# Modulation products with the weights stationary, and the order of the first chunk's preparation, in an AdaLN block of attention and feed-forward

## The chip, the cores and the metric

The kernel runs on one core of a Trainium2 chip. The core has five engines with their own instruction streams: TensorE (PE, matrix products; its weight loads are shown apart as PEld), VectorE (DVE), ScalarE (ACT), GpSimd (POOL) and SyncE (SP), which here issues all the DMAs. They work side by side and wait for each other on semaphores. The metric is the device time of one execution in microseconds (us). The kernel before takes 2703.71 us, the median of three runs (2703.3 to 2704.29).

## The reference

```python
mod = (silu(c) @ wmod).reshape(8, 6, 1, 512)          # c 8x512, wmod 512x3072
sa, ca, ga, sb, cb, gb = (mod[:, i] for i in range(6))
ga, gb = (2*(g >= 0) - 1) * maximum(abs(g), 0.25)      # for each of the two
h = layernorm(x) * (1 + ca) + sa                       # x 8x1024x512
x = x + ga * attention(h)          # 4 heads of 128, rotary on half of a head, causal softmax
h = layernorm(x) * (1 + cb) + sb
x = x + gb * (relu(h @ W1 + b1) @ W2 + b2)             # 512 -> 2048 -> 512
```

All is float32. So that TensorE can run its fast float32 format and still be exact, most operands are split into a high and a low part, and a product is three matmuls: high by high, low by high, high by low (the helper `three`, L349 to L351).

## The kernel before, in words

The work has four long stages: the projections to q, k and v; attention with its output product; the first product of the feed-forward part; the second. This change touches the start-up and the projections alone.

The 8x1024 tokens are cut into 16 chunks of 512. A chunk n passes through this chain. Its rows are loaded (`xn`), DVE makes mean and variance of each (`statistics`, L1308 and L1310), POOL makes 1/std (`deviation`, L1641 and L1643), SP stores both to DRAM (`store_stats`, L394, four small DMAs) and loads them back, spread over all partitions (`load_stats`, L401). The chunk is also loaded transposed (`xt`); DVE subtracts the mean (`centre`, L1317), POOL multiplies by 1/std (`scale`, L1648), ACT applies the modulation and makes the high part (`normalised`, L970 and L973), DVE makes the low part (`hT_low`, L1321). Then PE computes 12 blocks of 12 matmuls (`project`): E and O blocks (the rotary halves), S blocks (the rest of q and k) and V blocks. E0, O0, S0 and S1 use the columns of wq, V the columns of wv, and E1, O1 (blocks 6 and 7), S2 and S3 those of wk. The preparation of chunk n+1 runs beside the blocks of chunk n. A block's result goes through one of four PSUM banks to a stage in SBUF, and from there to DRAM (L411 for q and k, L418 for v); one of six q/k stages is free again when its DMA has landed.

The weights are loaded by `load_weights(j)` (j = 0, 1, 2 for wq, wk, wv; L433), ACT makes their high part (`weights_high`, L960), and the low part is made by DVE for wq and wk (`weights_low`, L1270) and by POOL for wv (L1741). The first V block of chunk 0 (block 2) waits for the low part of wv, and block 6 for that of wk.

The modulation silu(c) @ wmod is made in three pieces of 1024 columns, all in plain float32. `modulation(j)` on PE (L723) takes silu(c), 128x8, as the stationary operand and streams 512 columns of wmod, 8 matmuls in all; the result is 8x1024 with the batch on the partitions. ACT copies it to SBUF (L955), PE turns it into columns by 8 transposes (`turn_modulation`, L736), and DVE makes the columns that other steps use (L1279 on). Piece 0 is made at the start, ahead of chunk 0. Piece 1 stands on PE behind the blocks of chunk 1 and its turn behind block 1 of chunk 2; piece 2 behind chunk 4, its turn in chunk 5.

The order on every engine is the order in which the code is written. ACT's start is: high part of wq, copy of the modulation's rows, four pairs of `normalised`, high part of wk, then of wv. DVE's is: `centre` four times, low part of wq, modulation columns, `hT_low` four times, low part of wk, statistics of chunk 1. POOL's is: `deviation(0)`, `scale` four times, low part of wv, `deviation(1)`.

## Time and profile before

| | |
|---|---|
| median of three runs | 2703.71 us |
| the profiled execution's own time | 2702.61 us |
| its span, first to last instruction | 2700.8 us |
| PE busy | 2620.2 us (97%) |
| DVE, ACT, POOL busy | 1656.9, 1235.5, 1199.8 us |

PE is busy nearly throughout but for the first 89 us and some waits at the borders of the stages. The slices of the page show the first fortieth (67 us) with PE at 4 tenths. Since DVE, ACT and POOL are busy for less than two thirds of the span, what they do costs time only where PE waits for it.

### The profile page before, as it was taken

To read this page: it belongs to the slowest core of one execution; us is meant where nothing else is said; L and a number is where in the kernel's file an instruction comes from. 1 tells how busy PE (TensorE), PEld (TensorE's weight loads), DVE (VectorE), ACT (ScalarE), POOL (GpSimd) and SP (SyncE) were. 2 spreads that over 40 slices of the span, in tenths; PEclk is the share of its full clock that TensorE was granted. 3 is DMA by queue.
4 is the path that set the end of the run, shared out by engine and by line. 5 is a ranking of instruction groups with operands and counts; after the bars stand their busy time and mean duration, and the time that the engine had idled before them with its cause. 6 is when DMAs were issued, how large, how long until landed. Compare 5 with 4: busy or idle time off the path is not lost.

```text
span 2700.8 us, 34519 instructions
## 1 busy us (share of the span) xinstructions
PE 2620.2 (97%) x12424; PEld 2176.0 (81%) x12424; DVE 1656.9 (61%) x2855; ACT 1235.5 (46%) x2248; POOL 1199.8 (44%) x786
## 2 busy tenths in 40 slices
PE   4999999998999999999889999999999999999999
PEld 2687888877888888888777888888888888888887
DVE  3454555437777777777665544454435776677776
ACT  2233333337666666666433333333333544444443
POOL 3343334448777777777355544554442021011110
PEclk8999999999999999999999999999999999999999
DMA  6887878733333333333256555654565777767775
GB/s 182 225 200 142 179 186 183 170 127 95 114 114 118 117 114 118 114 111 109 90 199 213 185 183 200 214 186 173 212 237 215 274 255 258 251 233 249 254 255 172
DMA packets 260826, 488.08 MB, mean 181 GB/s; under 512 B 45600, under 2 KB 82720, under 8 KB 260656
## 3 DMA queue, kind: packets, MB, share of 16 engines
q1 hardware_dynamic: 260656, 485.89, 57.7%
q8 instruction: 98, 1.61, 0.3%
q14 instruction: 72, 0.59, 0.1%
HBM read 284.35 MB, written 201.46 MB: 180 GB/s over the span
## 4 chain that ended last, share of the span: by engine, by line
PE 83%; DVE 6%; DMA 4%; ACT 3%; issue 3%; POOL 1%; SPq 1%; ACTq 0%; DVEq 0%; POOLq 0%
PE banks L349 26%; PE banks L351 26%; PE banks L350 26%; PE banks L804 4%; ACT probs L1031 1%; DMA operand<-a_operands 1%; DVE x_res L1391 1%; DVE pT_lo L1373 1%; DMA ln_stats<-mean_rstd 1%; DVE operand_lo L1498 1%; DVE x_group L1456 1%; PE banks L723 1%; DVE h2T_lo L1464 0%; DMA qk_rows<-qk_stage 0%; DVE x_out L1520 0%
## 5 line engine op out<-in xcount | busy, mean ns | idle before, releaser
L1672 POOL TENSOR_SCALAR probs<-probs,inv_sum 128x384 f32<-128x384 f32 (+5 forms) x256 | 387.9, 1524 | 202.8 <-DVE inv_sum L1360 201.0
L1148 ACT ACTIVATE operand_hi<-operand 128x512 fp32r<-128x512 f32 x448 | 279.8, 631 | 311.2 <-PE banks L351 268.8
L1498 DVE TENSOR_TENSOR operand_lo<-operand,operand_hi 128x512 fp32r<-128x512 f32 x448 | 314.6, 722 | 172.8 <-ACT operand_hi L1148 169.9
L349 PE MATMUL banks<-h2T_hi,w_hi 128*128 128x512 f32 x1024 | 400.0, 391 | 8.9 <-DVE h2T_lo L1464 5.0
L351 PE MATMUL banks<-h2T_hi,w_lo 128*128 128x512 f32 x1024 | 400.6, 391 | 0.0
L350 PE MATMUL banks<-h2T_lo,w_hi 128*128 128x512 f32 x1024 | 400.1, 391 | 0.0
L349 PE MATMUL banks<-operand_hi,w_combo_hi 128*128 128x512 f32 x896 | 349.0, 389 | 2.5 <-DVE operand_lo L1498 2.4
L350 PE MATMUL banks<-operand_lo,w_combo_hi 128*128 128x512 f32 x896 | 348.6, 389 | 0.0
L351 PE MATMUL banks<-operand_hi,w_combo_lo 128*128 128x512 f32 x896 | 348.6, 389 | 0.0
L1125 ACT ACTIVATE a_stage<-banks,b_columns 128x512 f32<-128x512 f32 x256 | 173.1, 683 | 261.0 <-PE banks L351 247.6
L1731 POOL TENSOR_SCALAR x_out<-x_out,mod_columns 128x1024 f32<-128x1024 f32 x32 | 62.0, 1957 | 451.5 <-DMA x_out<-x1T 451.5
L1373 DVE TENSOR_TENSOR pT_lo<-banks,pT_hi 128x512 fp32r<-128x512 f32 (+3 forms) x384 | 211.4, 551 | 74.4 <-ACT pT_hi L1040 74.1
L1031 ACT ACTIVATE probs<-banks,neg_max 128x128 f32<-128x128 f32 (+7 forms) x256 | 189.9, 742 | 106.6 <-DVE neg_max L1353 106.5
L349 PEld LDWEIGHTS banks<-h2T_hi,w_hi 128*128 128x128 f32 x1024 | 192.9, 188 | 52.0 <-DVE h2T_lo L1464 5.9
L350 PEld LDWEIGHTS banks<-h2T_lo,w_hi 128*128 128x128 f32 x1024 | 192.8, 188 | 40.8
L351 PEld LDWEIGHTS banks<-h2T_hi,w_lo 128*128 128x128 f32 x1024 | 192.8, 188 | 40.5
L1353 DVE CUSTOM_DVE_ANT_0 banks<-banks,mask 128x128 f32<-128x128 f32 (+7 forms) x256 | 194.0, 758 | 49.0 <-PE banks L351 49.0
L1040 ACT ACTIVATE pT_hi<-banks 128x512 fp32r<-128x512 f32 (+3 forms) x384 | 185.4, 492 | 84.1 <-PE banks L804 84.0
L349 PE MATMUL banks<-hT_hi,wqk_hi 128*128 128x512 f32 x512 | 201.1, 393 | 17.3 <-DVE hT_lo L1321 13.8
L351 PE MATMUL banks<-hT_hi,wqk_lo 128*128 128x512 f32 x512 | 200.4, 391 | 0.0
L350 PE MATMUL banks<-hT_lo,wqk_hi 128*128 128x512 f32 x512 | 200.3, 391 | 0.0
L349 PEld LDWEIGHTS banks<-operand_hi,w_combo_hi 128*128 128x128 f32 x896 | 168.2, 188 | 38.9 <-DVE operand_lo L1498 3.2
(142 smaller groups left out, 5470.2 us busy)
## 6 DMA issues: line engine op xcount, KB each, us to landing
operand<-a_operands SPq DMA_DIRECT2D x224, 512.0 KB, 5.0
a_operands<-a_stage SPq DMA_DIRECT2D x64, 1024.0 KB, 4.8
a_operands<-a_stage SPq DMA_DIRECT2D x64, 768.0 KB, 4.0
qk_rows<-qk_stage SPq DMA_DIRECT2D x128, 256.0 KB, 4.2
xn<-in_x SPq DMA_DIRECT2D x16, 1024.0 KB, 5.9
xt<-in_xT SPq DMA_DIRECT2D x16, 1024.0 KB, 8.1
v_rows<-v_stage SPq DMA_DIRECT2D x64, 256.0 KB, 4.0
x_res<-in_xT SPq DMA_DIRECT2D x64, 256.0 KB, 2.5
```

The costliest lines, as they stand in the source:

```text
L349: pe.matmul(out, a_hi, b_hi, start=start, stop=False)
L350: pe.matmul(out, a_hi, b_lo, start=False, stop=False)
L351: return pe.matmul(out, a_lo, b_hi, start=False, stop=stop)
L804: ins = pe.transpose(pT_ps[c % 2][:, o:o + P], probs[:, col:col + P], ident[:])
L1031: act.activation(in_halves(probs[:, p_column(i):p_column(i + 1)], i), score_halves(s_ps[n % 2], i), ACT.Exp, bias=neg_max[:, par, i:i + 1] ...
L1040: act.activation(pT_hi[:, c % TURNED, c0:], pT_ps[c % 2][:, c0:], ACT.Copy).then_inc(pT_hi_done, 1)
L1125: act.activation(a_stage[:, n % 2, tile, :], a_ps[(4 * n + q) % 4], ACT.Relu, bias=b1_cols[:, block:block + 1]).then_inc(relu_done, 1)
L1148: act.activation(op_hi[step % RINGS][:], operand[r % 4][:, step % 2, :], ACT.Copy).then_inc(op_hi_done, 1)
L1353: dve.tensor_tensor_reduce(out=s, in0=s, in1=in_halves(mask[:, (NT - 1 - i) * P:], i), scale=-1.0, scalar=-3.0 * MASKED, op0=ALU.add, op1= ...
L1373: dve.tensor_tensor(pT_lo[:, c % TURNED, c0:], pT_ps[c % 2][:, c0:], pT_hi[:, c % TURNED, c0:].bitcast(F32), ALU.subtract).then_inc(pT_lo_ ...
L1498: dve.tensor_tensor(op_lo[step % RINGS][:], operand[step // 2 % 4][:, step % 2, :], op_hi[step % RINGS][:].bitcast(F32), ALU.subtract).the ...
L1672: pool.tensor_scalar(p, p, inv_sum[:, g % 2, i:i + 1], None, ALU.mult).then_inc(norm_done, 1)
```

## The change

It has five parts.

1. Modulation: the stationary operand is now a 128x128 block of wmod and the streamed one is silu(c), 8 columns. The result stands on the partitions as columns at once, in the bank where the transposes put it before. There are 32 matmuls for a piece in place of 8. ACT's copy and PE's eight transposes go, and DVE's column step waits for the matmuls directly.
2. In chunk 0 the scaling by 1/std is done by DVE (`first_scale`), right behind each `centre`, and no longer by POOL; DVE's modulation columns stand behind the second of these pairs.
3. Low parts: DVE makes those of wq (now between `hT_low` 1 and 2) and wv, POOL that of wk. ACT makes the high part of wv ahead of that of wk.
4. SP loads the rows of chunk 1 ahead of the weights wv and wk, and wv ahead of wk.
5. PE's waits follow: block 2 of chunk 0 waits for DVE's second low part, block 6 for POOL's.

```diff
--- before.py
+++ after.py
@@ -198,7 +198,6 @@
         wv_lo = placed("wv_lo", PLACE["wv_lo"], [P, KB, D], F32R)
         weight_stage = placed("weight_stage", PLACE["weight_stage"], [P, 3, KB, D])
         wmod = [placed("wmod0", PLACE["wmod0"], [P, KB, 2 * D]), placed("wmod1", PLACE["wmod1"], [P, KB, 2 * D])]
-        rows = [placed("mod_rows0", PLACE["rows0"], [B, 2, D]), placed("mod_rows1", PLACE["rows1"], [B, 2, D])]
         hT_hi = [placed(f"hT{j}_hi", PLACE[f"hT{j}"], [P, KB, CW], F32R) for j in range(2)]
         hT_lo = [placed(f"hT{j}_lo", PLACE[f"hT{j}"] + 8, [P, KB, CW], F32R) for j in range(2)]
         xt = placed("xt", PLACE["xt"], [P, 2, KB, CW])
@@ -261,7 +260,7 @@
             return scratches[f if f < 2 else 2 + f % 2]
 
         ring = [bank(4 + j) for j in range(4)]
-        mod_ps, mod_cols_ps = bank(0, 2), bank(2)
+        mod_cols_ps = bank(2)
         s_ps = [bank(0, 2), bank(2, 2)]
         pT_ps = [bank(4), bank(5)]
         o_ps = [bank(6), bank(7)]
@@ -286,8 +285,7 @@
         silu_steps = sem("silu_steps")
         silu_exp = sem("silu_exp_done")
         silu_done = sem("silu_done")
-        mod_multiplied, mod_copied = sem("mod_multiplied"), sem("mod_rows_copied")
-        mod_turned, mod_done = sem("mod_turned"), sem("mod_columns_done")
+        mod_multiplied, mod_done = sem("mod_multiplied"), sem("mod_columns_done")
         gate_steps = sem("gate_steps")
         mask_cleared = sem("mask_cleared")
         weights_hi, weights_lo, weights_lo_pool = sem("weights_hi"), sem("weights_lo"), sem("weights_lo_pool")
@@ -424,7 +422,7 @@
                     sp.wait_ge(weights_lo, 2)
                     sp.wait_ge(weights_lo_pool, 1)
                 if j == 2:
-                    sp.wait_ge(mod_turned, 2)
+                    sp.wait_ge(mod_multiplied, 2)
                 for kb in range(KB):
                     sp.dma_start(wmod[j > 0][:, kb, :], t["wmod"][kb * P:(kb + 1) * P, 2 * j * D:2 * (j + 1) * D]
                                  ).then_inc(wmod_in[j], 16)
@@ -576,11 +574,11 @@
             store_stats(0)
             load_weights(0)
             load_stats(0)
+            load_xn(1)
+            load_weights(2)
             load_weights(1)
-            load_weights(2)
             sp.dma_start(cos[:], t["cos"]).then_inc(tables_in, 16)
             sp.dma_start(sin[:], t["sin"]).then_inc(tables_in, 16)
-            load_xn(1)
             load_xt(1)
             load_xn(2)
             sp.wait_ge(mask_cleared, 1)
@@ -718,23 +716,16 @@
                 pe.wait_ge(wmod_in[j], 16 * KB)
                 if j == 0:
                     pe.wait_ge(silu_done, 1)
-                for r in range(2):
-                    for kb in range(KB):
-                        ins = pe.matmul(mod_ps[0:B, r * D:(r + 1) * D], silu[:, kb, :], wmod[j > 0][:, kb, r * D:(r + 1) * D],
-                                        start=kb == 0, stop=kb == KB - 1)
-                ins.then_inc(mod_multiplied, 1)
-
-            def turn_modulation(j):
-                pe.wait_ge(mod_copied, j + 1)
-                if j == 0:
-                    pe.wait_ge(ident_in, 16)
-                if j > 0:
+                else:
                     pe.wait_ge(mod_done, j)
                 for r in range(2):
                     for m in range(KB):
                         c = (r * KB + m) * B
-                        ins = pe.transpose(mod_cols_ps[:, c:c + B], rows[j > 0][:, r, m * P:(m + 1) * P], ident[0:B, 0:B])
-                ins.then_inc(mod_turned, 1)
+                        cols = slice(r * D + m * P, r * D + (m + 1) * P)
+                        for kb in range(KB):
+                            ins = pe.matmul(mod_cols_ps[:, c:c + B], wmod[j > 0][:, kb, cols], silu[:, kb, :],
+                                            start=kb == 0, stop=kb == KB - 1)
+                ins.then_inc(mod_multiplied, 1)
 
             def project(n, s):
                 kind, j = BLOCKS[s]
@@ -745,9 +736,9 @@
                     if n == 0:
                         pe.wait_ge(weights_lo, 1)
                 if n == 0 and s == 2:
+                    pe.wait_ge(weights_lo, 2)
+                if n == 0 and s == 6:
                     pe.wait_ge(weights_lo_pool, 1)
-                if n == 0 and s == 6:
-                    pe.wait_ge(weights_lo, 2)
                 if index >= 4:
                     m, s4 = divmod(index - 4, len(BLOCKS))
                     kind4, j4 = BLOCKS[s4]
@@ -789,6 +780,8 @@
 
             def turn_probs(c):
                 g, group, j = chunk_of(c)
+                if c == 0:
+                    pe.wait_ge(ident_in, 16)
                 if j == 0 and group == 0:
                     pe.wait_ge(norm_done, NT * g + 4)
                 if j == 0 and group == 1:
@@ -891,14 +884,11 @@
                     output(u, h, o_ps[bank_], 2 * (g - 1) + 1 if bank_ == 1 else 2 * (g - 1), u if u > 8 * (B - 1) else u - 1)
 
             modulation(0)
-            turn_modulation(0)
             for n in range(CHUNKS):
                 for s in range(len(BLOCKS)):
                     project(n, s)
                     if n == CHUNKS - 1:
                         row(s - 2)
-                    if n in (2, 5) and s == 1:
-                        turn_modulation(1 if n == 2 else 2)
                 if n in (1, 4):
                     modulation(1 if n == 1 else 2)
 
@@ -948,12 +938,6 @@
 
         @block.scalar
         def _(act):
-            def modulation(j):
-                act.wait_ge(mod_multiplied, j + 1)
-                if j > 1:
-                    act.wait_ge(mod_turned, j)
-                act.activation(rows[j > 0][:].rearrange("b r d -> b (r d)"), mod_ps[0:B, :], ACT.Copy).then_inc(mod_copied, 1)
-
             def weights_high(j):
                 hi = wv_hi[:] if j == 2 else wqk_hi[:, :, j * D:(j + 1) * D]
                 act.wait_ge(weights_in[j], 16)
@@ -993,7 +977,7 @@
             def q_high(g):
                 act.wait_ge(q_in, 48 * (g + 1))
                 if g == 0:
-                    act.wait_ge(mod_turned, 3)
+                    act.wait_ge(mod_multiplied, 3)
                 if g == 1:
                     act.wait_ge(bn_done, TILES * CHUNKS)
                 if g >= 2:
@@ -1152,11 +1136,10 @@
             act.wait_ge(half_set, 2)
             act.activation(mean_of[:], fill[:], ACT.Copy).then_inc(mean_made, 1)
             weights_high(0)
-            modulation(0)
             for kb in range(KB):
                 normalised(0, kb)
+            weights_high(2)
             weights_high(1)
-            weights_high(2)
             for n in range(CHUNKS):
                 for s in range(len(BLOCKS)):
                     block_copied(n, s)
@@ -1170,8 +1153,6 @@
                         normalised(n + 1, s - 5)
                     if n == CHUNKS - 1:
                         slot_work(s - 2)
-                if n in (1, 4):
-                    modulation(1 if n == 1 else 2)
 
             for slot in range(10, LAST_SLOT + 1):
                 slot_work(slot)
@@ -1264,15 +1245,19 @@
 
         @block.vector
         def _(dve):
-            def weights_low(j):
-                cols = slice(j * D, (j + 1) * D)
-                dve.wait_ge(weights_hi, j + 1)
-                dve.scalar_tensor_tensor(out=wqk_lo[:, :, cols], in0=weight_stage[:, j], scalar=1.0 / DH if j == 0 else 1.0,
-                                         in1=wqk_hi[:, :, cols].bitcast(F32), op0=ALU.mult, op1=ALU.subtract
+            def query_low():
+                dve.wait_ge(weights_hi, 1)
+                dve.scalar_tensor_tensor(out=wqk_lo[:, :, 0:D], in0=weight_stage[:, 0], scalar=1.0 / DH,
+                                         in1=wqk_hi[:, :, 0:D].bitcast(F32), op0=ALU.mult, op1=ALU.subtract
                                          ).then_inc(weights_lo, 1)
 
+            def value_low():
+                dve.wait_ge(weights_hi, 2)
+                dve.tensor_tensor(wv_lo[:].rearrange("p k d -> p (k d)"), weight_stage[:, 2].rearrange("p k d -> p (k d)"),
+                                  wv_hi[:].rearrange("p k d -> p (k d)").bitcast(F32), ALU.subtract).then_inc(weights_lo, 1)
+
             def modulation(j):
-                dve.wait_ge(mod_turned, j + 1)
+                dve.wait_ge(mod_multiplied, j + 1)
                 raw = mod_cols_ps[:, 0:2 * KB * B].rearrange("p (r m b) -> p r m b", r=2, m=KB)
                 first, second = 2 * j, 2 * j + 1
                 if j == 0:
@@ -1315,6 +1300,11 @@
                     dve.wait_ge(xt_in[n % 2], 16 * (n // 2 + 1))
                 x = xt[:, n % 2, kb, :]
                 dve.tensor_tensor(x, x, mr[:, n % 2, 0, :], ALU.subtract).then_inc(centred, 1)
+
+            def first_scale(kb):
+                dve.wait_ge(centred, kb + 1)
+                x = xt[:, 0, kb, :]
+                dve.tensor_tensor(x, x, mr[:, 0, 1, :], ALU.mult).then_inc(scaled, 1)
 
             def hT_low(n, kb):
                 dve.wait_ge(hT_hi_done, n * KB + kb + 1)
@@ -1530,11 +1520,15 @@
                 statistics(0, i)
             for kb in range(KB):
                 centre(0, kb)
-            weights_low(0)
-            modulation(0)
-            for kb in range(KB):
+                first_scale(kb)
+                if kb == 1:
+                    modulation(0)
+            for kb in range(2):
                 hT_low(0, kb)
-            weights_low(1)
+            query_low()
+            for kb in range(2, KB):
+                hT_low(0, kb)
+            value_low()
             for i in range(TILES):
                 statistics(1, i)
             for n in range(CHUNKS):
@@ -1735,11 +1729,9 @@
             pool.memset(mask[:, 0:(NT - 1) * P], 0.0).then_inc(mask_cleared, 1)
             pool.wait_ge(half_set, 2)
             deviation(0)
-            for kb in range(KB):
-                scale(0, kb)
             pool.wait_ge(weights_hi, 3)
-            pool.tensor_tensor(wv_lo[:].rearrange("p k d -> p (k d)"), weight_stage[:, 2].rearrange("p k d -> p (k d)"),
-                               wv_hi[:].rearrange("p k d -> p (k d)").bitcast(F32), ALU.subtract).then_inc(weights_lo_pool, 1)
+            pool.tensor_tensor(wqk_lo[:, :, D:2 * D], weight_stage[:, 1], wqk_hi[:, :, D:2 * D].bitcast(F32), ALU.subtract
+                               ).then_inc(weights_lo_pool, 1)
             deviation(1)
             for n in range(CHUNKS):
                 for s in range(len(BLOCKS)):
```

The start of DVE's order, before (`xt` is the transposed chunk, `wqk_lo` the low part of wq or wk, `mod_columns` the modulation):

```order
L1317 TENSOR_TENSOR xt<-xt,mean_rstd_rows 128x512 [waits xt0_loaded,mean_rstd_rows0_loaded]
L1317 TENSOR_TENSOR xt<-xt,mean_rstd_rows 128x512 x3
L1270 SCALAR_TENSOR_TENSOR wqk_lo<-weight_stage,wqk_hi 128x4x512 [waits weights_hi]
L1279 COPY mod_columns<-banks 128x32 [waits mod_turned]
L1280 TENSOR_SCALAR mod_columns<-banks 128x32
L1321 TENSOR_TENSOR hT_lo<-xt,hT_hi 128x512 [waits hT_hi_done] x4
L1270 SCALAR_TENSOR_TENSOR wqk_lo<-weight_stage,wqk_hi 128x4x512 [waits weights_hi]
```

and in the changed kernel:

```order
L1302 TENSOR_TENSOR xt<-xt,mean_rstd_rows 128x512 [waits xt0_loaded,mean_rstd_rows0_loaded]
L1307 TENSOR_TENSOR xt<-xt,mean_rstd_rows 128x512 [waits x_centred]
L1302 TENSOR_TENSOR xt<-xt,mean_rstd_rows 128x512
L1307 TENSOR_TENSOR xt<-xt,mean_rstd_rows 128x512 [waits x_centred]
L1264 COPY mod_columns<-banks 128x32 [waits mod_multiplied]
L1265 TENSOR_SCALAR mod_columns<-banks 128x32
L1302 TENSOR_TENSOR xt<-xt,mean_rstd_rows 128x512
L1307 TENSOR_TENSOR xt<-xt,mean_rstd_rows 128x512 [waits x_centred]
L1302 TENSOR_TENSOR xt<-xt,mean_rstd_rows 128x512
L1307 TENSOR_TENSOR xt<-xt,mean_rstd_rows 128x512 [waits x_centred]
L1311 TENSOR_TENSOR hT_lo<-xt,hT_hi 128x512 [waits hT_hi_done] x2
L1250 SCALAR_TENSOR_TENSOR wqk_lo<-weight_stage,wqk_hi 128x4x512 [waits weights_hi]
```

Four multiplications have come in and the modulation's columns have moved ahead of half of the chunk; the first low part of the weights has moved between the second and the third `hT_low`, and the second one is now that of wv.

The start of PE's order, before (`wmod_73` is piece 0 of wmod, `mod_rows_75` ACT's copy):

```order
L723 MATMUL banks<-wmod_73,silu 8x512 [waits silu_done,wmod0_loaded]
L723 MATMUL banks<-wmod_73,silu 8x512 x7
L736 MATMUL banks<-ident,mod_rows_75 128x8 [waits ident_loaded,mod_rows_copied]
L736 MATMUL banks<-ident,mod_rows_75 128x8 x7
L349 MATMUL banks<-hT_hi,wqk_hi 128x512 [waits weights_lo,hT_lo_done]
```

and in the changed kernel:

```order
L726 MATMUL banks<-silu,wmod_73 128x8 [waits silu_done,wmod0_loaded]
L726 MATMUL banks<-silu,wmod_73 128x8 x31
L347 MATMUL banks<-hT_hi,wqk_hi 128x512 [waits weights_lo,hT_lo_done]
L348 MATMUL banks<-hT_lo,wqk_hi 128x512
L349 MATMUL banks<-hT_hi,wqk_lo 128x512
```

The transposes with their wait for ACT's copy are gone, and 32 matmuls with 8 streamed columns stand in place of 8 with 512.

ACT's start from the high part of wq on, before:

```order
L960 ACTIVATE wqk_hi<-weight_stage 128x4x512 [waits weights0_loaded]
L955 ACTIVATE mod_rows_75<-banks 8x1024 [waits mod_multiplied]
L970 ACTIVATE xt<-xt,mod_columns 128x512 [waits x_scaled,mod_columns_done]
L973 ACTIVATE hT_hi<-xt 128x512 [waits h_done]
L970 ACTIVATE xt<-xt,mod_columns 128x512 [waits x_scaled]
...
L973 ACTIVATE hT_hi<-xt 128x512 [waits h_done]
L960 ACTIVATE wqk_hi<-weight_stage 128x4x512 [waits weights1_loaded]
L960 ACTIVATE wv_hi<-weight_stage 128x2048 [waits weights2_loaded]
```

and in the changed kernel:

```order
L944 ACTIVATE wqk_hi<-weight_stage 128x4x512 [waits weights0_loaded]
L954 ACTIVATE xt<-xt,mod_columns 128x512 [waits x_scaled,mod_columns_done]
L957 ACTIVATE hT_hi<-xt 128x512 [waits h_done]
L954 ACTIVATE xt<-xt,mod_columns 128x512 [waits x_scaled]
...
L957 ACTIVATE hT_hi<-xt 128x512 [waits h_done]
L944 ACTIVATE wv_hi<-weight_stage 128x2048 [waits weights2_loaded]
L944 ACTIVATE wqk_hi<-weight_stage 128x4x512 [waits weights1_loaded]
```

The copy of the modulation's rows is gone, and the last two lines have changed places.

## Rows read from the trace of the kernel before

**Rows 1.** Stretches: us, busy (count) of PE, PEld, DVE, ACT, POOL, clock, DMA.
```profile
0.00:89.00 89.00, 47.43 (x180) 32.58 (x180) 39.21 (x59) 22.62 (x29) 31.03 (x26) 0.88 0.72 191
89.00:560.00 471.00, 470.84 (x2047) 379.94 (x2048) 225.77 (x334) 150.25 (x231) 186.77 (x140) 1.00 0.79 179
```

**Rows 2.** Waits over the span: who waited for whom, us in total, times, longest.
```profile
PE banks L349 <- DVE hT_lo L1321: 13.8, 3, 11.9
...
PE banks L349 <- ACT qk_stage L991: 3.5, 1, 3.5
...
PE banks L349 <- POOL wv_lo L1741: 0.7, 1, 0.7
```

**Rows 3.** The chain that ended last, first 120 us: start, us, what.
```profile
39.84 0.82 ACT xt L970
...
47.22 1.81 ACT wv_hi L960
...
49.09 4.91 POOL wv_lo L1741
...
55.36 0.37 SPq L394
...
56.80 9.16 DMA ln_stats<-mean_rstd
...
76.10 12.39 DMA qk_rows<-qk_stage
```

**Rows 4.** Timeline of DVE: start, us, engine, line, operation, out<-in, count.
```profile
31.71 4.63 DVE L1317 TENSOR_TENSOR xt<-xt,mean_rstd_rows 128x512 f32<-128x512 f32 x4 [17.92 <-DMA mean_rstd_rows<-ln_stats]
36.26 3.35 DVE L1270 SCALAR_TENSOR_TENSOR wqk_lo<-weight_stage,wqk_hi 128x2048 fp32r<-128x2048 f32 x1
...
39.63 0.17 DVE L1280 TENSOR_SCALAR mod_columns<-banks 128x32 f32<-128x32 f32 x1
...
45.45 0.69 DVE L1321 TENSOR_TENSOR hT_lo<-xt,hT_hi 128x512 fp32r<-128x512 f32 x1 [0.67 <-ACT hT_hi L973]
47.25 2.29 DVE L1270 SCALAR_TENSOR_TENSOR wqk_lo<-weight_stage,wqk_hi 128x2048 fp32r<-128x2048 f32 x1 [1.11 <-ACT wqk_hi L960]
...
70.95 1.29 DVE L1317 TENSOR_TENSOR xt<-xt,mean_rstd_rows 128x512 f32<-128x512 f32 x2 [12.62 <-DMA mean_rstd_rows<-ln_stats]
```

**Rows 5.** Timeline of ACT, chunk 0.
```profile
41.22 0.80 ACT L970 ACTIVATE xt<-xt,mod_columns 128x512 f32<-128x512 f32 x1
```

**Rows 6.** Timeline of PE around piece 1 of the modulation and its turn.
```profile
120.61 0.39 PE L351 MATMUL banks<-wv_hi,hT_lo 128*128 128x512 f32 x1
...
127.89 0.50 PE L349 MATMUL banks<-hT_hi,wqk_hi 128*128 128x512 f32 x1
...
133.24 0.39 PE L351 MATMUL banks<-hT_hi,wqk_lo 128*128 128x512 f32 x1
...
134.14 0.50 PE L349 MATMUL banks<-wv_hi,hT_hi 128*128 128x512 f32 x1
```

**Rows 7.** Timeline of PEld, the eight transposes of piece 1.
```profile
133.56 0.56 PEld L736 LDWEIGHTS banks<-ident,mod_rows 8*128 8x128 f32 x8 [0.35 <-issue]
```

**Rows 8.** Timeline of PE, attention: split matmuls with 128 streamed columns.
```profile
604.83 0.27 PE L350 MATMUL banks<-k,q 128*128 128x128 f32 x1
604.94 0.28 PE L351 MATMUL banks<-k,q 128*128 128x128 f32 x1
```

**Rows 9.** Line L723: weight loads of 8 columns, ns min/median/max.
```profile
L723 PEld LDWEIGHTS banks<-wmod,silu x48: 86/90/137, 15.2 to 232.9; 128*8 128x8 f32 x48
```

**Rows 10.** Three slices of 1 us around a wait of PE, columns as in rows 1.
```profile
85.00:86.00 1.00, 0.70 (x4) 0.24 (x2) 0.00 (x0) 0.00 (x0) 0.00 (x0) 1.00 0.68 55
90.00:91.00 1.00, 1.00 (x5) 0.76 (x4) 0.00 (x0) 0.09 (x1) 0.00 (x0) 0.65 0.94 219
93.00:94.00 1.00, 1.00 (x4) 0.77 (x3) 0.24 (x1) 0.00 (x0) 0.00 (x0) 0.65 1.11 401
```

**Rows 11.** DMA issues of the first 70 us: count, KB each, median us to landing.
```profile
weight_stage<-in_wqkv SPq DMA_DIRECT2D x3, 1024.0 KB, 10.4
```

## The prediction, on record before the run

> **What bounds the kernel now.** I read the stretches first. From 89 to 560 us PE is busy 470.84 of 471.00 us at a clock of 1.00, while no other engine reaches half [rows 1]: in the projections every microsecond that PE works more or less is a microsecond of the end. In the first 89 us PE is busy for 47.43 only [rows 1]; there the preparation sets the pace. The waits say where [rows 2]: 11.9 us for the first `hT_low`, 0.7 us for the low part of wv, 3.5 us for a q/k stage. The chain of waits joins them [rows 3]: ACT's first `normalised` at 39.84, the high part of wv at 47.22, POOL's low part of wv from 49.09 to 54.00, then `deviation(1)`, the statistics' stores from 55.36, their landing 9.16 us after 56.80, the reload, and the store of a q/k stage from 76.10 that lands at 88.49. What is late on this chain at 54 us is late at 89 us, and from there PE works without a gap. So two sums matter: by how much the chain moves at 54 us, and how much work on PE the modulation costs after 89 us (pieces 1 and 2; piece 0 lies ahead of the chain).
>
> **Term 1, the start of chunk 0.** DVE begins `centre` at 31.71, when the spread statistics land [rows 4]. SP's order up to their load is as before, so I keep that time. The four took 4.63 us, 1.16 each, beside POOL's scaling; two with POOL at rest took 1.29, so 0.60 each and 0.69 for one alone [rows 4]. In the changed kernel POOL is idle there. Centre and scale alternate, and each scale waits for its centre: 0.73 us for that step (0.69 and a semaphore, estimated at 0.04), 0.60 where the next doesn't wait. Scale 1 ends at 31.71 + 0.73 + 0.60 + 0.73 + 0.69 = 34.46, and the two column steps end about 0.2 us later, at 34.63; before, the second ran from 39.63 to 39.80 [rows 4]. ACT starts `normalised` 0.04 us behind it as before, at 34.67 in place of 39.84: 5.17 us earlier. The low part of wq (3.35 us, [rows 4]) no longer stands ahead of it, nor does ACT's copy. Scales 2 and 3 end near 36.0 and 37.3; ACT, at 1.38 us a pair (39.84 to 41.22, [rows 3, 5]), asks for them at 37.4 and 38.8, so they are hidden under it.
>
> ACT's sequence from there is as long as before (the two high parts only change places), so the last one ends at 49.02 - 5.17 = 43.85. Before, that was wv and POOL followed at 49.09; now it is wk, and POOL starts its low part at 43.92. With 4.91 us as before [rows 3] it ends at 48.83 in place of 54.00. `deviation(1)` needs the statistics of chunk 1 too: DVE does `hT_low` 0 and 1 until 38.5, the low part of wq in 2.29 (the unhindered one, [rows 4]) until 40.7, `hT_low` 2 and 3 until 41.95, the low part of wv until 44.4, and four statistics of 0.8 us until 47.7. That is 1.1 us ahead of POOL. The chain moves by -5.1.
>
> Here DVE's low part of wv and POOL's of wk overlap from 43.9 to 44.4. Before, the same two engines overlapped from 49.09 to 49.54 (47.25 + 2.29, [rows 4]), and the 4.91 us hold whatever that cost, so I add nothing. The Trainium skill, page "SBUF — State Buffer", section "Who interferes with whom", has it that a VectorE instruction with two SBUF inputs and a GpSimd instruction that reads SBUF lock each other out for a whole instruction. Its rule speaks against a low part on DVE while POOL works; by it POOL would wait until 44.4 and then need about 4.5 us, the same end. The rule agrees with DVE's slowed rows in the trace.
>
> PE itself starts at 42.0 in place of 46.20 (`hT_low` 3 ended at 46.14, [rows 4]), 4.2 us earlier, and block 2 no longer waits 0.7 us [rows 2]; it reaches the end of chunk 0 about 4.9 us earlier and finds chunk 1 ready 5.1 us earlier. Both fit the chain, which decides. All later DMAs on the chain keep their order, so I carry -5.1 to 89 us. Bounds: -4.4 (POOL fully held up) and -5.4.
>
> The load order costs nothing if the weights are there in time: ACT asks for wv at 40.1 and wk at 42.0. The three loads took 10.4 us in the median [rows 11]; those of wk and wv were issued from 25.8 on, so the later one was there at about 37; 1 MB more ahead of it, at some 380 GB/s 2.8 us, makes 39.9. Cover: 2 us.
>
> **Term 2, pieces 1 and 2 on PE.** Before: the last projection matmul is issued at 120.61 and takes 0.23 of PE's time, so the block ends at 120.84; chunk 2 starts at 127.89: 7.05 us. The turn: 133.47 to 134.14, 0.67 us. Each restart costs 0.11 us more in its first matmul. Sum 7.94 for a piece [rows 6]. Now: 32 float32 matmuls. The 8 before show as 16 weight loads each time (48 in all for three pieces, [rows 9]), so 32 become 64 loads, each followed by 8 columns. The trace has no plain float32 load of 128 columns. From below: the transposes' loads of 128 columns follow at (0.56 - 0.14) / 7 = 0.06 us [rows 7], so 3.8 us. The nearest: split matmuls with 128 streamed columns follow at 0.11 us [rows 8], where 128 columns alone would need about 0.06, so the load sets it: 64 x 0.11 = 7.0. From above: a load of 0.22 would give 14.1; a load of 8 columns takes 90 ns against 86 at best [rows 9], which leaves little room for so steep a price per column. I take 0.11, and 0.3 us for gaps at either end: 7.3 in place of 7.94, -0.6 for each of two pieces, -1.2. Piece 0 runs from 15.2 at no more than 0.22 for each load (half clock), so until 29.3, hidden under the wait to 34.4. ACT's copies 1 and 2 go from an engine with time to spare: nothing.
>
> **Sum.** -5.1 - 1.2 = -6.3 against the profiled execution's 2702.6 (span 2700.8 and 1.8 around it): 2696.3. The median lies 1.1 higher, which gives 2697.4.
>
> **Rivals.**
> *The clock falls in pieces 1 and 2.* PE now streams 8 columns in about 0.11 us and is otherwise loading weights. If this counts as rest, the clock falls. After the wait at 85.5 us the clock fell at 90.30, 4.8 us after the last matmul, and stayed at 1.2 GHz until 93.70, 3.4 us [rows 10]. Priced by that: after 4.8 us 43 of 64 loads are done, the other 21 take 0.22 in place of 0.11, +2.3, and the next 3.4 us run at half speed, +1.7: +4.0 for a piece, +8.0 in all. 2697.4 + 8.0 = 2705.4, slower than before. It decides from a clock lost for over 6.3 us of work in the two together. Bounds: nothing, and +17.4 if both pieces run wholly at half speed. For it: PE streams nothing for most of each 0.11 us. Against it: before the fall in rows 10 PE did nothing at all, and here it is never idle. The Trainium skill, page "TensorE: Matmul & The Clock Gate", section "What's actually happening", says the gate follows how busy the PE array has been lately; whether loading weights is being busy it does not say. Were it not, the rival's 2705.4 holds; were it, the forecast. No row of this trace decides.
> *The float32 load of 128 columns costs 0.22 us.* Pieces 1 and 2 take 14.4 us each, +12.9 in all; piece 0 at half clock takes 28 us, ends at 43.4, and the chain is 3.9 later than before: 2720. It starts to hurt at the front from 0.30 us a load at 1.2 GHz. Rows 9 speak against it.
> *The front gives less*, by a wait for weights that land behind chunk 1's rows, or since a later DMA of the chain takes as long in absolute time: -3 in place of -5.1, 2699.5.
>
> **How the numbers follow.** Forecast 0.50, clock 0.38, dear loads 0.06, smaller front 0.06. The forecast's own range is 2696.0 to 2699.0. To hold eight in ten the range must take in most of the clock's case: 2695.8 to 2707.0. A change under 0.2% (5.4 us) can't be told from none: the border is 2698.3. The forecast lies below it with four of five of its chance (0.40), the clock's case with a little (0.02): faster 0.42. Slower than 2709.1 are the dear loads and the clock's upper end: 0.09. Same: 0.49.
>
> **What the profile will show.** Right: ACT's first `normalised` near 34.7, PE's first projection near 42.0, POOL's low part of wk ending near 48.8, PE without a gap from about 84 us, loads of a piece 0.11 us apart, and a clock of 1.00 through pieces 1 and 2 and behind them. Wrong: a clock of 0.50 in or behind a piece; a piece longer than 8 us; ACT waiting for a weight load at 40 or 42 us; or the wait for a q/k stage ending later than 85 us, which would say that the DMAs did not move with the chain.

## The result, and the profile after

The changed kernel takes 2707.91 us (median of 12 runs, 2704.55 to 2711.26), the kernel before 2703.2 us beside it (12 runs, 2699.35 to 2706.26). The ratio is 1.0019 with a 95% interval of 1.0011 to 1.0026: a little slower, where the forecast was 2697.4 and the range ended at 2707.0. The profiled execution took 2710.95 us, with a span of 2708.8 us.

| place | before | after | difference |
|---|---|---|---|
| first `centre` of chunk 0 (landing of the statistics) | 31.71 | 32.60 | +0.9 |
| PE's first projection | 46.20 | 42.85 | -3.4 |
| POOL starts its low part | 49.09 | 44.83 | -4.3 |
| PE goes on after the wait for the q/k stage | 89.16 | 85.03 | -4.1 |
| first v matmul of chunk 2 (behind piece 1) | 134.14 | 135.78 | +1.6 |
| first v matmul of chunk 5 (behind piece 2) | 240.08 | 245.73 | +5.7 |
| first score matmul | 573.22 | 578.74 | +5.5 |

So some 4 us are won by 89 us, and 9.8 us are lost again on PE around the two pieces. The first half in rows: DVE's timeline after the change (columns as in [rows 4]),

```profile
32.60 0.69 DVE L1302 TENSOR_TENSOR xt<-xt,mean_rstd_rows 128x512 f32<-128x512 f32 x1 [18.46 <-DMA mean_rstd_rows<-ln_stats]
33.32 0.69 DVE L1307 TENSOR_TENSOR xt<-xt,mean_rstd_rows 128x512 f32<-128x512 f32 x1
...
35.36 0.18 DVE L1265 TENSOR_SCALAR mod_columns<-banks 128x32 f32<-128x32 f32 x1
```

then ACT,

```profile
35.58 0.81 ACT L954 ACTIVATE xt<-xt,mod_columns 128x512 f32<-128x512 f32 x1 [2.37 <-DVE mod_columns L1265]
```

and the chain of waits, which answers to [rows 3] place by place:

```profile
41.15 1.80 ACT wv_hi L944
...
44.83 4.89 POOL wqk_lo L1733
...
51.07 0.37 SPq L392
...
52.51 9.85 DMA ln_stats<-mean_rstd
...
72.49 11.87 DMA qk_rows<-qk_stage
```

The links are the same as before, each about 4 us earlier, and the gain reaches PE:

```profile
85.03 0.65 PE L347 MATMUL banks<-hT_hi,wqk_hi 128*128 128x512 f32 x1 [3.06 <-ACT qk_stage L975]
```

The second half is PE's timeline around piece 1, to be read against [rows 6]. Each of the 32 plain float32 matmuls of a piece shows as two records, each with a weight load of its own, so a piece is 64 loads (`x64`):

```profile
116.68 11.21 PE L726 MATMUL banks<-silu,wmod 128*128 128x8 f32 x64
127.74 0.77 PE L347 MATMUL banks<-hT_hi,wqk_hi 128*128 128x512 f32 x1
128.31 0.63 PE L348 MATMUL banks<-hT_lo,wqk_hi 128*128 128x512 f32 x1
...
132.58 0.60 PE L349 MATMUL banks<-hT_hi,wqk_lo 128*128 128x512 f32 x1
133.01 0.41 PE L347 MATMUL banks<-hT_hi,wqk_hi 128*128 128x512 f32 x1
```

The piece holds PE for 127.74 - 116.68 = 11.06 us, and the 12 matmuls behind it follow each other at 0.43 us in place of 0.23. The stretches name the reason (columns as in [rows 1], the clock third from the end):

```profile
118.00:119.00 1.00, 1.00 (x11) 1.00 (x10) 0.00 (x0) 0.00 (x0) 0.00 (x0) 1.00 0.51 145
119.00:120.00 1.00, 1.00 (x8) 1.00 (x8) 0.00 (x0) 0.00 (x0) 0.00 (x0) 0.68 1.28 226
120.00:121.00 1.00, 1.00 (x6) 1.00 (x6) 0.00 (x0) 0.00 (x0) 0.00 (x0) 0.50 0.77 209
...
132.00:133.00 1.00, 1.00 (x3) 0.72 (x3) 0.00 (x0) 0.00 (x0) 0.00 (x0) 0.50 0.00 0
133.00:134.00 1.00, 1.00 (x6) 0.81 (x5) 0.72 (x2) 0.00 (x0) 0.00 (x0) 0.99 0.00 0
```

PE is busy throughout, and yet its clock falls to 0.50, 1.2 GHz, 2.7 us into the piece, and rises 13.7 us later, behind twelve matmuls of the next block. Piece 2 does the same:

```profile
228.27 10.26 PE L726 MATMUL banks<-silu,wmod 128*128 128x8 f32 x64
238.37 0.77 PE L347 MATMUL banks<-hT_hi,wqk_hi 128*128 128x512 f32 x1
```

It takes 10.10 us, and the first nine matmuls behind it are slow. From 89 to 560 us the mean clock is now 0.97 (1.00 before, [rows 1]):

```profile
89.00:560.00 471.00, 471.00 (x2094) 393.18 (x2093) 224.92 (x333) 144.00 (x222) 184.27 (x139) 0.97 0.80 174
```

### The profile page after: what moved, and what is told of

The parts are those of the page before. It is cut to its first block, busy times and chain, and to the rows that moved or that the text cites. A ratio compares the mean times of both kernels' runs of the same rounds, so it can differ in the third digit from the quotient of the medians.

```text
span 2708.8 us, 34754 instructions
## 1 busy us (share of the span) xinstructions
PE 2633.9 (97%) x12544; PEld 2208.4 (82%) x12544; DVE 1660.1 (61%) x2859; ACT 1232.0 (45%) x2245; POOL 1190.7 (44%) x782
## 4 chain that ended last, share of the span: by engine, by line
PE 83%; DVE 6%; DMA 4%; ACT 3%; issue 2%; POOL 1%; SPq 1%; ACTq 0%; DVEq 0%; POOLq 0%
PE banks L347 26%; PE banks L349 26%; PE banks L348 26%; PE banks L797 4%; ACT probs L1015 1%; DMA operand<-a_operands 1%; DVE x_res L1381 1%; DVE pT_lo L1363 1%; PE banks L726 1%; DMA ln_stats<-mean_rstd 1%; DVE operand_lo L1488 1%; DVE h2T_lo L1454 0%; DMA qk_rows<-qk_stage 0%; DVE x_out L1510 0%; DMA a_operands<-a_stage 0%
```

## The experiments

Two theories stood against each other. *The clock*: a row of weight loads with 8 streamed columns between them lets the clock fall, and that is the whole loss; the start's gain is real. *The piece itself*: 64 loads are dear, or the restart is, at any clock. Ratios are to the kernel before, run alternately with each, with 95% intervals; its own median was 2699.5 to 2701.07 us in these runs, so the absolute times below are not to be set against 2703.2. The name in brackets is the one by which the expectations call a kernel. The diffs show the lines that matter; `...` stands for lines left out.

**The new start, old modulation after chunk 1 (e1_front).** Pieces 1 and 2 go back to 8 matmuls with silu stationary, ACT's copy and the turn; piece 0 and the rest stay as in the changed kernel.

```diff
                 if n in (1, 4):
-                    modulation(1 if n == 1 else 2)
+                    modulation_rows(1 if n == 1 else 2)
...
+                    if n in (2, 5) and s == 1:
+                        turn_modulation(1 if n == 2 else 2)
...
```

> The changed kernel with pieces 1 and 2 of the modulation in their old form (silu(c) stationary, 512 columns of wmod streamed, ACT's copy, eight transposes); piece 0 and the whole start stay changed. Theory A (the start gains, and the clock that falls in pieces 1 and 2 takes it back with more): clock 1.00 from 116 to 135 us and from 227 to 245 us, a piece 7 us and its turn 0.7 us as before, and 4 to 5 us less than the kernel before: near 2698.7 us where that is 2703.2. Theory B (the gain of the start is lost on the way, whatever the modulation does): no difference from the kernel before, 2703.

2696.44 us, ratio 0.9988 (0.998 to 0.9997). The clock is back:

```profile
115.00:140.00 25.00, 25.00 (x101) 15.96 (x100) 7.52 (x19) 3.72 (x6) 6.56 (x6) 1.00 0.65 119
```

The first v matmul of chunk 5 comes at 234.33, 5.75 us before its old place, and the first score matmul at 567.48, 5.74 before. The start alone is a gain; the ratio's 3 us, with their interval, are a weaker witness of its size than the trace.

**The new modulation, old start (e2_mod).** The kernel before with the modulation as changed (PE's 32 matmuls in place of 8, no copy by ACT, no turn), and nothing else.

```diff
-                        ins = pe.transpose(mod_cols_ps[:, c:c + B], rows[j > 0][:, r, m * P:(m + 1) * P], ident[0:B, 0:B])
+                        for kb in range(KB):
+                            ins = pe.matmul(mod_cols_ps[:, c:c + B], wmod[j > 0][:, kb, cols], silu[:, kb, :],
+                                            start=kb == 0, stop=kb == KB - 1)
...
```

> The kernel before with the new modulation alone, in all three pieces (wmod stationary, no copy, no transposes); the start is as before. Theory A: pieces 1 and 2 cost 5.8 and 4.0 us more than before, as in the changed kernel's trace against the block that follows; sum +9.8, near 2713 us, with a clock of 0.50 in the second half of both pieces and in the matmuls behind them. Theory B: the modulation costs what the count of loads at 0.11 us says, 0.6 us less a piece, near 2702 us.

2711.89 us (5 runs), ratio 1.0045 (1.0033 to 1.0058). Piece 1 takes 130.12 - 119.09 = 11.03 us, and the clock goes the same way:

```profile
119.09 11.17 PE L726 MATMUL banks<-silu,wmod 128*128 128x8 f32 x64
130.12 0.77 PE L347 MATMUL banks<-hT_hi,wqk_hi 128*128 128x512 f32 x1
```

```profile
119.00:123.00 4.00, 4.00 (x33) 3.96 (x31) 0.00 (x0) 0.60 (x1) 0.00 (x0) 0.85 0.97 303
123.00:134.00 11.00, 11.00 (x44) 10.23 (x44) 0.00 (x0) 0.00 (x0) 0.00 (x0) 0.50 0.48 175
```

The modulation alone costs 12 us (0.45%), more than the changed kernel loses. Here the clock stayed at 1.00 after the q/k wait, where in the changed kernel it fell (matmuls 0.43 us apart from 85.03 to 88.67); that is why the two are 2.4 us apart at the start of piece 1 (116.68 and 119.09) and not the 5 us of POOL's low part.

**64 streamed columns (e3_wide).** The same 64 loads, but each followed by silu eight times over. Only the first 8 of the 64 results are read.

```diff
-                            ins = pe.matmul(mod_cols_ps[:, c:c + B], wmod[j > 0][:, kb, cols], silu[:, kb, :],
+                            ins = pe.matmul(mod_cols_ps[:, c:c + B * WIDE].rearrange("p (x b) -> p x b", x=WIDE),
+                                            wmod[j > 0][:, kb, cols], silu[:, kb:kb + 1, :].to_broadcast([P, WIDE, B]),
...
```

> The changed kernel, with silu(c) streamed 8 times over in each of its small matmuls (64 columns in place of 8, of which the first 8 results are used); loads, their number and order are the same. Theory A (too little is streamed): the loads still follow at about 0.11 us, since 64 columns need less than that, the clock stays at 1.00 or falls later, pieces 1 and 2 take 7.1 us; near 2697.5 us. Theory C (it is the 64 loads of 128 columns in themselves that bring the clock down, whatever is streamed between them): the clock falls as in the changed kernel, near 2708 us.

2694.01 us, ratio 0.9975 (0.9966 to 0.9984). PE and the stretch around piece 1:

```profile
116.28 7.25 PE L727 MATMUL banks<-silu,wmod 128*128 128x64 f32 x64
123.34 0.48 PE L348 MATMUL banks<-hT_hi,wqk_hi 128*128 128x512 f32 x1
```

```profile
116.00:130.00 14.00, 14.00 (x95) 12.79 (x95) 2.96 (x6) 0.60 (x1) 0.00 (x0) 1.00 0.50 171
```

Eight times the streamed work makes the piece 4.0 us shorter: 7.06 us, 0.11 us a load, with the clock at 1.00. The loads, their number and their order are the same, so at this length of row the streamed columns decide whether the clock stays, and the clock is the loss. By 240 us this kernel is 11.7 us ahead of the changed one (234.03 against 245.73, chunk 5); the two ratios differ by 0.44%, 11.9 us. The theory of a dear piece falls.

What 64 columns do not do shows in piece 0, which PE begins after 15 us of rest:

```profile
15.71 13.91 PE L727 MATMUL banks<-silu,wmod 128*128 128x64 f32 x64 [15.71 <-DMA wmod<-in_wmod]
```

That is 0.217 us a load to the end, half the pace of piece 1, and 8 columns do no better (13.82 us in the changed kernel). In the kernel before, piece 0 streamed 512 columns a matmul, and its loads, 0.85 us apart at first, were 0.43 apart from 19.01 on, 3.9 us after its start. So 64 columns kept the full pace for 7.06 us where PE had it, and did not bring it up in 13.9 us where PE had it not; no run shows whether they would keep it through a longer row. (The profile's clock reads 1.00 in those first microseconds of the changed kernel and of this one, which the pace contradicts; from 85 us on clock and pace agree.)

**Eight loads at a time (e4_spread).** Pieces 1 and 2 with 8 columns again, as eight groups of 8 loads behind blocks 4 to 11 of chunks 1 and 4.

```diff
-                if n in (1, 4):
-                    modulation(1 if n == 1 else 2)
+                    if n in (1, 4) and s >= 4:
+                        modulation(1 if n == 1 else 2, [s - 4])
...
```

> The changed kernel, with pieces 1 and 2 cut into eight groups of four small matmuls (8 loads), one behind each of the blocks 4 to 11 of chunks 1 and 4. Theory A: between the groups the projections stream, the clock stays at 1.00; a group costs 0.9 us and a restart 0.2, so a piece 8.8 us against 7.94 of the kernel before; near 2700.4 us. Theory C (loads bring the clock down): 64 loads still stand there, and the clock falls somewhere in chunks 1 and 4; above 2703.

2696.14 us, ratio 0.9979 (0.9969 to 0.9988).

```profile
95.54 0.95 PE L727 MATMUL banks<-silu,wmod 128*128 128x8 f32 x8
96.35 0.49 PE L347 MATMUL banks<-wv_hi,hT_hi 128*128 128x512 f32 x1
```

A group takes 0.81 us and the clock is 1.00 from 75 to 250 us, through both pieces. Three blocks with their groups take 11.02 us (96.35 to 107.37) in place of 8.16, so a group costs 0.95 with its restart and a piece 7.6, less than the 8.8 that I expected; the clock held behind the q/k wait too. So 8 columns are no harm in themselves; an unbroken row of such loads is.

**The modulation with 64 columns on the old start (e8_mod_wide).** The kernel of the second experiment with the edit of the third.

> e2_mod (the kernel before with the new modulation alone) with silu(c) streamed 8 times over, 64 columns. Theory A: clock 1.00 through both pieces, each 7.1 us and no turn, 0.8 us less than before a piece: ratio to the kernel before 0.9994, and the start's gain absent. Rival (the new form of the modulation also shortens the start, since piece 0 needs no turn): 1 us or more below that.

2696.82 us, ratio 0.9989 (0.998 to 0.9998). PE's first projection and POOL's low part come 14.49 and 17.38 us after the landing, exactly as in the kernel before: a piece 0 without its turn gives the start nothing. That fills the table:

| | old modulation for pieces 1, 2 | 8 columns | 64 columns |
|---|---|---|---|
| old start | 1 | 1.0045 | 0.9989 |
| new start | 0.9988 | 1.0019 | 0.9975 |

Down each column the new start gives 0.12 to 0.26%, 3 to 7 us. Along each row the change from 64 to 8 columns costs 0.44 and 0.56%, 12 and 15 us.

**What in the start gives the gain.** Three parts were undone one by one on the kernel with 64 columns; these diffs are against it. First the scaling of chunk 0 back on POOL (e6_pool):

```diff
                 centre(0, kb)
-                first_scale(kb)
...
+            for kb in range(KB):
+                scale(0, kb)
```

> e3_wide with the scaling of chunk 0 back on POOL (beside DVE's centring), all else as there. Theory A (the scaling's place gives part of the start's gain): four scalings at 2.06 us end 8.3 us after the first centring began to end, near 41 us, so ACT's fourth pair, the high parts and POOL's low part of wk come 1.5 to 2 us later, and the end with them: ratio to the kernel before about 0.998. Rival (the modulation columns' earlier place alone gives all): as e3_wide, 0.9975, with PE's first projection at the same time.

2694.0 us, ratio 0.9977 (0.9968 to 0.9986), no different from 0.9975. POOL's timeline:

```profile
32.28 6.67 POOL L1643 TENSOR_TENSOR xt<-xt,mean_rstd_rows 128x512 f32<-128x512 f32 x4 [16.91 <-DVE xt L1304]
44.14 5.43 POOL L1736 TENSOR_TENSOR wqk_lo<-weight_stage,wqk_hi 128x2048 fp32r<-128x2048 f32 x1 [5.19 <-ACT wqk_hi L946]
```

Counted from the landing (31.52 here), POOL starts its low part after 12.62 us, against 12.23 in the changed kernel. The scaling takes 1.67 us a tile there, less than I had expected, and ACT at 1.4 us a pair hardly has to wait. The low part itself is 0.5 us longer than the 4.89 of the changed kernel, and DVE's low part of wv says why:

```profile
42.83 2.28 DVE L1258 TENSOR_TENSOR wv_lo<-weight_stage,wv_hi 128x2048 fp32r<-128x2048 f32 x1
```

POOL starts 0.97 us before this ends (42.83 + 2.28 = 45.11); in the changed kernel the overlap was 0.44 us (42.98 + 2.29 = 45.27 against 44.83). Without the overlap the two low parts are 4.46 and 4.45 us, that of the kernel before is 4.46 too (4.91 less 0.45, [rows 3, 4]), and DVE's is as long as alone. So these rows come out as if POOL stood still until DVE's instruction was done, which is what the prediction worked out for this place (about 4.5 us behind it).

Then the order of the weights (e7_order), with the makers of the two low parts and PE's waits to match:

```diff
-            load_xn(1)
-            load_weights(2)
             load_weights(1)
+            load_weights(2)
...
-            weights_high(2)
             weights_high(1)
+            weights_high(2)
...
```

> e3_wide with the order of the loads and of the second and third low parts as in the kernel before (rows of chunk 1 behind the weights; ACT wk before wv; DVE makes wk's low part, POOL wv's; PE's waits to match). Theory: POOL's piece ends as early as now, near 49.7 us, and PE comes to block 2 at 50.9 us, so this part of the change is worth nothing: ratio as e3_wide, 0.9975. Rival: block 2 waits again by some 0.5 us or more and the chain carries it on: 0.1 to 1 us over e3_wide.

2693.02 us, ratio 0.9977 (0.9968 to 0.9987). POOL's low part of wv ends as PE comes to it, and the wait of [rows 2] is all but gone with this order too:

```profile
44.68 4.92 POOL L1735 TENSOR_TENSOR wv_lo<-weight_stage,wv_hi 128x2048 fp32r<-128x2048 f32 x1 [29.26 <-ACT wv_hi L946]
```

```profile
49.65 0.50 PE L348 MATMUL banks<-wv_hi,hT_hi 128*128 128x512 f32 x1
```

Last the two column steps of DVE (e9_cols_late), put behind all centring and scaling and the low part of wq, with the scaling still on DVE:

```diff
                 first_scale(kb)
-                if kb == 1:
-                    modulation(0)
-            for kb in range(2):
-                hT_low(0, kb)
             query_low()
-            for kb in range(2, KB):
+            modulation(0)
+            for kb in range(KB):
                 hT_low(0, kb)
```

> e3_wide with DVE's two column steps of piece 0 back behind all four pairs of centre and scale and behind the low part of wq, as in the kernel before; the low part of wq stands ahead of all four low parts of the chunk. Theory (the columns' place on DVE is the start's gain): ACT's first pair begins some 7.9 us after the statistics land, against 8.1 in the kernel before and 3.0 in e3_wide; PE's first projection and POOL's third low part come 4 to 5 us later than in e3_wide, and the ratio to the kernel before is that of e8_mod_wide, 0.9989. Rival (the other parts carry some of it): below 0.998.

2697.86 us, ratio 0.999 (0.9982 to 0.9999); the old start with this modulation had 0.9989. ACT waits for the columns again,

```profile
40.99 0.81 ACT L956 ACTIVATE xt<-xt,mod_columns 128x512 f32<-128x512 f32 x1 [7.21 <-DVE mod_columns L1267]
```

7.84 us after the landing (33.15) in place of 2.98. The opposite test (e10_cols_only) moves these steps alone ahead in the old start, with 64 columns:

```diff
                 centre(0, kb)
+                if kb == 1:
+                    modulation(0)
             weights_low(0)
-            modulation(0)
```

> e8_mod_wide (start as in the kernel before, new modulation with 64 streamed columns) with one edit: DVE's two column steps of piece 0 stand behind the second centring, ahead of the rest of DVE's work. Theory: ACT's first pair begins when POOL's first scaling is done, 2.5 us after the statistics land; POOL's scalings at 2.06 us then set the pace, and POOL's low part begins 14.2 us after the landing against 17.4 before and 12.2 in the changed kernel: two thirds of the start's gain, ratio 0.9978 where e3_wide has 0.9975 and e8_mod_wide 0.9989. Rival (without the scaling on DVE nothing is gained): 0.9989.

2696.31 us, ratio 0.9986 (0.9977 to 0.9995). ACT's first, third and fourth pair of chunk 0, and POOL's scaling:

```profile
34.88 0.81 ACT L956 ACTIVATE xt<-xt,mod_columns 128x512 f32<-128x512 f32 x1 [1.90 <-POOL xt L1632]
...
38.17 0.81 ACT L956 ACTIVATE xt<-xt,mod_columns 128x512 f32<-128x512 f32 x1 [0.20 <-POOL xt L1632]
...
41.44 0.81 ACT L956 ACTIVATE xt<-xt,mod_columns 128x512 f32<-128x512 f32 x1 [1.79 <-POOL xt L1632]
```

```profile
33.14 8.26 POOL L1632 TENSOR_TENSOR xt<-xt,mean_rstd_rows 128x512 f32<-128x512 f32 x4 [18.02 <-DVE xt L1300]
```

POOL comes to its low part 46.59 - 32.37 = 14.22 us after the landing, against 17.38 before and 12.23 in the changed kernel: the columns' place alone gives 3.2 of the 5.15 us. The rest needs DVE's low part of wq out of the way of POOL's fourth tile, by its place (as with POOL's scaling above, where two `hT_low` stand ahead of it) or by scaling on DVE.

In the total 0.9986 falls short of the 0.9978 that I expected, and the intervals of 0.9986, 0.9989 and 0.9975 overlap, so this split rests on the traces. The end of the wait for the q/k stage, counted from the landing, tells the same as POOL's start:

| start | PE goes on, us after the landing |
|---|---|
| old (before, e2_mod, e8_mod_wide) | 57.45, 56.39, 56.46 |
| old, columns early (e10_cols_only) | 53.41 |
| new (changed, e1_front, e3_wide, e4_spread) | 52.43, 51.63, 51.59, 50.77 |
| new, order of weights as before (e7_order) | 51.19 |
| new, scaling on POOL (e6_pool) | 52.09 |
| new, columns late (e9_cols_late) | 56.04 |

Like starts scatter by 1.1 and 1.7 us, so the scaling and the order can't be told from nothing here, while the columns' place is worth 3 us alone and 4 when it is taken away.

**Piece 1 in PE's waits (e5_fill).** The kernel with 64 columns, its piece 1 as groups behind the last block of chunk 0 and the first three of chunk 1, where PE waits for the q/k stage; piece 2 spread in chunk 4.

```diff
+                    if n == 0 and s == len(BLOCKS) - 1:
+                        modulation(1, [0])
+                    if n == 1 and s < 3:
+                        modulation(1, [[1, 2, 3, 4], [5, 6], [7]][s])
+                    if n == 4 and s >= 4:
+                        modulation(2, [s - 4])
...
```

> e3_wide with the eight groups of piece 1 (0.9 us each) moved into PE's waits: one behind the last block of chunk 0, four behind block 0 of chunk 1, two behind block 1, one behind block 2; piece 2 spread behind blocks 4 to 11 of chunk 4. Where the chain of statistics and stores ends stays as it is. Theory: the waits of 0.4 and 2.9 us there take up 3.3 us of the piece, and with PE streaming in them the clock no longer falls at 85 to 89 us (1.7 us): 4 to 5 us under e3_wide, near 1.0061 times less than the kernel before without it... in numbers, a ratio to the kernel before of about 0.996. Rival: the waits end later in proportion, since the chain hangs on PE's blocks, and nothing is gained over e3_wide (0.9975).

2689.89 us (5 runs), ratio 0.9963 (0.995 to 0.9975): 10 us better than the kernel before, and the lowest ratio of all. Its interval overlaps that of e3_wide; in the traces the first score matmul comes at 561.61 against 567.02 there.

```profile
81.43 3.68 PE L728 MATMUL banks<-silu,wmod 128*128 128x64 f32 x32
84.92 0.48 PE L348 MATMUL banks<-hT_hi,wqk_hi 128*128 128x512 f32 x1
```

```profile
76.00:110.00 34.00, 34.00 (x183) 29.25 (x182) 14.12 (x24) 8.42 (x15) 10.74 (x10) 1.00 0.88 200
```

Half of piece 1 runs where PE had stood still for 3.06 us in the changed kernel and 2.90 in e3_wide, and with the wait the clock's fall behind it is gone too.

## Why the prediction was wrong

**Term 1 held.** Counted from the landing, PE's first projection came after 10.25 us in place of 14.49, 4.24 earlier where 4.2 was worked out, and POOL's low part after 12.23 in place of 17.38, 5.15 earlier against 5.17. ACT's first `normalised` began 35.58 - 32.60 = 2.98 us after it, as summed (34.67 - 31.71 = 2.96). The carry to 89 us held as well: 4.13 earlier with a landing 0.89 later makes 5.0. That landing lay between 31.5 and 33.7 us in the traces, with the old start and the new; no edit explains it. The parts of the change that I priced at nothing (order of loads and of low parts) were worth nothing. The reason for the gain is narrower than the five parts of the change: it is the place of two short steps on DVE, far more than the move of the scaling.

**Term 2 is the step that failed.** Its price of 0.11 us a load was right and its count of 64 loads too: with the clock at 1.00 the piece takes 7.06 us. Wrong was the assumption under it, that the clock stays. Measured, piece 1 costs 11.06 us, 0.11 for the restart and 2.43 more in the block behind it (127.74 to 133.01 is 5.27 us for twelve matmuls, 2.84 at full clock with the restart), 13.6 in all against 7.94 before; piece 2 costs 10.10 + 0.11 + 1.79 = 12.0. That is +5.66 and +4.06, +9.7 together, in place of -1.2. With -5.0 for the start and +0.9 for the landing the sum is +5.6; the first score matmul shows +5.5 (578.74 - 573.22), and the medians say +4.7. The prediction had named both signs of this as wrong: a clock of 0.50 in a piece, and a piece longer than 8 us.

**The rival of the clock was the right mechanism, too small.** It put the fall 4.8 us into the piece and its length, in the slow part of the piece and behind it, at 8.0 us, both from [rows 10], where PE had stood still. In truth the clock fell after 2.7 and 3.7 us, and was low for 13.7 and about 10 us; so +4.0 a piece over the 7.3 us of the forecast became +6.3 and +4.7. Its 2705.4 and the 2707.0 at the end of my range were both low for this reason; 2697.4 and 11.0 make 2708.4, beside the 2707.91 measured. In the old start with the same modulation the clock fell after 2.7 and 3.8 us and was low for 13.7 and 10.2, so the two lengths are no chance of one execution. Its other end, a piece wholly at half speed, was never reached. I had called it undecided with no row to decide, and then given it less than the forecast; the argument against it, that PE is never idle, is the one the traces refute. The Trainium skill, page "TensorE: Matmul & The Clock Gate", section "What's actually happening", ties the clock to how busy the PE array has been lately. The runs fit this if a weight load counts for little of being busy, which they suggest and do not prove: 64 loads with 8 columns each lost the clock in 11.06 us of unbroken work, and the same 64 with 64 columns kept it.

**Dear loads** are out: 0.11 us at 2.4 GHz, and about 0.21 at 1.2, worked out from piece 1 (the 40 loads behind the fall took 127.74 - 119.36 = 8.4 us). Piece 0 took 13.82 us and was hidden, as expected. **A smaller front** is out as well.

What stays open: the execution's own drift behind 560 us. The profiled span grew by 8.0 us and the first score matmul by 5.5 only, while the medians differ by 4.7; single executions of one kernel lie up to 9.6 us apart, and I have no row that names the remainder. And the clock fell at the q/k wait in some executions and not in others: it stayed at 1.00 with waits of 2.08, 2.39 and 2.66 us (three of the kernels above) and fell with others of 2.47 to 3.46 us. What decides between them I did not settle.

## What to carry to other kernels

A matmul that streams few columns through freshly loaded weights costs its loads, and many in an unbroken row can lower TensorE's clock for themselves and for what follows, although the engine shows as busy all the time. Break such a row up between wide matmuls, put it where PE waits, or stream more columns than are needed (shown here for a row of 7 us that starts at full clock, and not for one that starts after rest), and read the granted clock in and behind the stretch, not the busy share. At the start of a kernel look for short steps that a long wait depends on and that stand behind long work in their engine's order: two steps of DVE, begun 0.1 us apart, were worth more than four multiplications moved to another engine.

## What the runs showed of the hardware

- TensorE's clock fell from 2.4 to 1.2 GHz while PE was never idle, 2.7 and 3.7 us into a row of 64 float32 loads with 8 streamed columns each (2.7 and 3.8 in the old start); with 64 columns each, or in rows of 8 loads between blocks, it stayed at 2.4.
- At 2.4 GHz 64 streamed columns cost no more than 8: the load of 128 columns sets 0.11 us either way (7.06 us for 64 with 64 columns; 0.81 for 8 with 8). At 1.2 GHz a load took about 0.21 (piece 1 behind the fall).
- After rest, a row of 64 such loads ran at 0.22 us a load to its end, with 64 columns each (13.91 us) as with 8 (13.82). The matmuls of 512 columns that filled the same place before doubled their pace 3.9 us after their start.
- POOL's multiplication of 128x512 took 1.67 us a tile beside DVE's centring and `hT_low`. Where DVE made the low part of wq beside the fourth tile, ACT got that tile 3.27 us after the third (38.17 and 41.44). DVE's low part of wq took 3.35 us then; the same work took 2.29 alone [rows 4].
- POOL's low part, 128x2048 from two inputs, took 4.89 us where it began 0.44 us before DVE's instruction of the same shape ended, and 5.43 where it began 0.97 us before. Behind that end it took 4.45 and 4.46 us, as if it had waited the instruction out, while DVE's stayed at 2.28 to 2.29.
